# Sharing tokens, weights and identities between two phases of a decoder layer, priming semaphores from five engines, and placing expert steps and weight loads anew

**Profile.** How to read it: one execution, slowest core, us unless ns; L and a number is a source line. 1 busy time by engine, 2 the same in 40 slices (tenths; PEclk the granted TensorE clock), 3 DMA queues, 4 the chain that set the end, 5 groups by cost and what they waited for, 6 DMA issues and landing times.

```text
span 1209.6 us, 14064 instructions
## 1 busy us (share of the span) xinstructions
PE 1049.6 (87%) x4920; PEld 824.9 (68%) x4920; DVE 704.0 (58%) x1151; ACT 404.3 (33%) x623; POOL 282.0 (23%) x239
## 2 busy tenths in 40 slices
PE   3899999999698405899969799997799998999997
PEld 2677777777576303677747677875677776778885
DVE  4545746566586715567654685772675866455542
ACT  4232424332243212253434143433225434322221
POOL 3245555555141200101132200131110113200022
PEclk9899999999898657899999899998899999999998
DMA  6113433523200044053363043437014436134421
GB/s 235 42 63 107 148 129 114 197 89 150 92 18 1 0 171 175 5 191 142 120 243 114 26 142 117 149 130 269 18 56 175 144 132 245 27 118 147 161 97 61
DMA packets 48544, 144.03 MB, mean 119 GB/s; under 512 B 3544, under 2 KB 14808, under 8 KB 42848
## 3 DMA queue, kind: packets, MB, share of 16 engines
q1 hardware_dynamic: 29408, 119.83, 27.3%
q10 hardware_dynamic: 19072, 23.35, 6.0%
HBM read 115.78 MB, written 27.39 MB: 118 GB/s over the span
## 4 chain that ended last, share of the span: by engine, by line
PE 39%; DVE 11%; issue 6%; DMA 3%; ACT 2%; POOL 2%; SPq 0%; DVEq 0%; ACTq 0%; POOLq 0%
PE f_h L115 7%; PE f_h L116 7%; PE f_h L117 7%; PE f_h L2154 3%; DMA f_down_raw<-in_down_stream 2%; PE f_y L115 2%; PE f_y L116 2%; PE f_y L117 2%; DVE f_q_mem L1917 2%; DVE f_work L1897 1%; PE f_y L2346 1%; DVE f_work L1889 1%; POOL f_down_lo L1491 1%; DVE f_row_max L1967 1%; PE f_z_sum L115 1%
## 5 line engine op out<-in xcount | busy, mean ns | idle before, releaser
L115 PE MATMUL f_h<-f_xT_hi,f_up 128*128 128x512 f32 x352 | 139.9, 398 | 0.2 <-issue 0.2
L116 PE MATMUL f_h<-f_xT_hi,f_up 128*128 128x512 f32 x352 | 138.3, 393 | 0.0
L117 PE MATMUL f_h<-f_xT_lo,f_up 128*128 128x512 f32 x352 | 137.4, 390 | 0.0
L115 PE MATMUL ring<-w_hi,xT_hi 128*128 128x512 f32 x256 | 110.6, 432 | 20.0 <-DVE w_lo L725 19.9
L1491 POOL TENSOR_TENSOR f_down_lo<-f_down_raw,f_down_hi 128x512 fp32r<-128x512 f32 x44 | 60.5, 1380 | 272.9 <-ACT f_down_hi L1541 272.9
L1694 ACT ACTIVATE f_work<-f_h 128x512 f32<-128x512 f32 x88 | 52.4, 595 | 170.8 <-PE f_h L2154 117.9
L1889 DVE TENSOR_TENSOR f_work<-f_work,f_weightT 128x512 f32<-128x512 f32 x88 | 62.4, 709 | 78.7 <-ACT f_work L1694 78.7
L116 PE MATMUL ring<-w_hi,xT_lo 128*128 128x512 f32 x256 | 103.4, 404 | 0.0
L117 PE MATMUL ring<-w_lo,xT_hi 128*128 128x512 f32 x256 | 103.4, 404 | 0.0
L1897 DVE TENSOR_TENSOR f_work<-f_h,f_work 128x512 f32<-128x512 f32 x88 | 60.9, 692 | 72.8 <-PE f_h L117 67.6
L1502 POOL TENSOR_TENSOR f_we<-f_we,f_rows 128x512 f32<-128x512 f32 (+1 forms) x24 | 26.5, 1136 | 313.5 <-ACT f_rows L1621 230.3
(11 more groups left out here) (306 smaller groups left out, 2291.0 us busy)
## 6 DMA issues: line engine op xcount, KB each, us to landing
f_up<-up_scratch SPq DMA_DIRECT2D x44, 1408.0 KB, 6.2
f_x<-x_scratch SPq DMA_DIRECT2D x11, 1024.0 KB, 8.8
f_down_raw<-in_down_stream ACTq DMA_DIRECT2D x44, 256.0 KB, 3.2
w_raw<-in_up_stream SPq DMA_DIRECT2D x11, 704.0 KB, 5.1
up_scratch<-scaled_x SPq DMA_DIRECT2D x11, 704.0 KB, 3.1
up_scratch<-scaled_w SPq DMA_DIRECT2D x11, 704.0 KB, 3.5
x_tok<-in_x SPq DMA_DIRECT2D x4, 1024.0 KB, 5.6
out<-f_x SPq DMA_DIRECT2D x8, 512.0 KB, 3.0
```

The costliest lines, as they stand in the source:

```text
L115: pe.matmul(out, lhs_hi, rhs_hi, start=start, stop=False)
L116: pe.matmul(out, lhs_lo, rhs_hi, start=False, stop=False)
L117: return pe.matmul(out, lhs_hi, rhs_lo, start=False, stop=stop)
```

**Starting point.**

| | us |
|---|---|
| median of 3 runs (lowest, highest) | 1210.58 (1209.41, 1212.73) |
| the profiled execution | 1211.71 |
| its span, first to last instruction | 1209.6 |
| phase 1, from the start to the last store's issue | 429.4 |
| phase 2, from its first DMA on | 768.7 |

**Task.**

```python
x = layernorm(x + attn(x, Wq, bq, ..., Wo, bo))       # chunked linear attention, rope, elu+1, gate
x = layernorm(x + xattn(x, w1[e], w2[e]))             # one expert per sequence: int8-quantised linears
x = layernorm(x + ffn(x, gate_w, w1, w3, w2, a*, b*)) # shared MLP, 8 LoRA adapters, top 2 per token

def smooth_quant_linear(x, w):
    s = sqrt(max(amax_x, eps) / max(amax_w, eps))     # per channel: maxima over rows
    xs, ws = x / s, w * s
    x_scale, w_scale = rowmax(abs(xs)) / 127, rowmax(abs(ws)) / 127
    return round(xs / x_scale) @ round(ws / w_scale).T * x_scale * w_scale.T
def ffn(x):                                           # for every token and its two experts e
    h1 = x @ w1.T + 2 * x @ A1[e].T @ B1[e].T         # likewise h3
    return sum(we * (act @ w2.T + 2 * act @ A2[e].T @ B2[e].T))   # act = silu(h1) * h3
```

**Change tried.**

- **Shared tiles.** `tokens`, `weights`, `ident` and `ident16` are allocated once, around both phases. Phase 1 leaves the normalised x2 in `tokens`, and phase 2 transposes it from there; x2 is still stored to DRAM, by phase 2's SP, and the expert's tokens are loaded over it after that. The identity is no longer loaded again. The adapter matrices and b2T are loaded into `weights` by phase 1's SP, after the last use of its contents there.
- **Priming.** Each engine primes a fifth of the semaphores, and clears those of its fifth that phase 1 used, one by one.
- **Prologue order.** ACT and DVE split the first two transposes ahead of the adapter matrices; the first weight load is issued after them; DVE does `channel_top` ahead of `choose`.
- **Expert steps.** `first_rows` moves from before `hidden` into its tile 0, `channel_rows` to the start of tile 1. In `between`, `first_maxima` goes to PE's end, `channel_ratio` and `channel_scale` into `normalise`, `root` behind the last piece of w2.
- **Loads.** `load_weights(b+1, 0)` moves from the start of `between` to tile 9 of `hidden`. SP loads slots 1 and 2 of `up` after the expert's tokens and no longer ahead of them.

```diff
+def prime(nc, semaphores, used):
+    def part(eng, n):
+        share = sorted(semaphores[n::5], key=lambda semaphore: semaphore.num)
+        for semaphore in share:
+            if semaphore.num in used:
+                eng.sem_clear(semaphore)
+        for semaphore in share:
+            eng.sem_inc(semaphore, PRIMED)
...
-        w_raw = sb("w_raw", [P, KT, D])
+        w_raw, ident, ident16 = shared.weights, shared.ident, shared.ident16
...
-        scaled = [sb("scaled_x", [P, TT, D]), sb("scaled_w", [P, TT, D])]
+        scaled = [shared.tokens, sb("scaled_w", [P, TT, D])]
...
+            def load_firsts():
+                sp.wait_ge(w_scaled[1], PRIMED + 1)
+                for dst, source in ((shared.a_raw, a13g.rearrange("(k p) n -> p k n", p=P)), (shared.b2_raw, b2T)):
+                    sp.dma_start(dst, source).then_inc(firsts_loaded, 16)
...
                 if has_expert(b):
+                    load_firsts()
                     store_x1(b)
-                    store_x2(0)
...
+        xe, we = shared.tokens, shared.weights
...
             def prepare(b):                                   # SP
-                sp.wait_ge(consts_loaded, PRIMED + 48)
-                sp.wait_ge(x2_loaded, PRIMED + 16)
-                load_up(0)
                 tokens_transposed(0)
+                sp.wait_ge(x2_stored, PRIMED + 16)
                 load_expert_tokens(0)
-                for f in range(1, SLOTS):
+                for f in range(SLOTS):
                     load_up(f)
...
             def between(b, expert, another):                  # SP
                 if expert:
-                    for f, done in ((2, FT - 3), (0, FT - 2)):
-                        sp.wait_ge(z_done, PRIMED + tiles(b, done))
-                        load_up(f)
+                    sp.wait_ge(z_done, PRIMED + tiles(b, FT - 2))
+                    load_up(0)
                     sp.wait_ge(summed, PRIMED + TT * (b + 1))
                     load_x3(x2_dram[bass.ds(b * T, T), :])
-                    sp.wait_ge(z_done, PRIMED + tiles(b, FT - 1))
-                    load_up(1)
                     tokens_transposed(b + 1)
                     if another:
-                        sp.wait_ge(x2_stored, PRIMED + 16 * (b + 1))
+                        sp.wait_ge(x2_stored, PRIMED + 16 * (b + 2))
                         load_expert_tokens(b + 1)
+                    load_up(1)
+                    load_up(2)
...
             def prepare(b):                                   # ACT
-                load_weights(0, 0)
+                x_hi(b, 0)
+                x_hi(b, 1)
                 sc.activation(a_hi[:, :, :], a_raw, ACT.Copy).then_inc(consts_ready, 1)
                 sc.activation(b2_hi[:, :], b2_raw, ACT.Copy).then_inc(consts_ready, 1)
-                for c in range(KT):
-                    x_hi(b, c)
+                x_hi(b, 2)
+                x_hi(b, 3)
+                load_weights(0, 0)
...
-                channel_rows(b, 0)
...                                                            # ACT, hidden
+                    if expert and f == 1:
+                        channel_rows(b, 0)
...
+                    if expert and f == 9 and not (isinstance(b, int) and b == B - 2):
+                        load_weights(b + 1, 0)
...                                                            # ACT, between
-                if another:
-                    load_weights(b + 1, 0)
...
-                if another:
-                    root(b + 1, 0)
                 next_down(b, 9)
                 next_down(b, 10)
                 if another:
-                    channel_rows(b + 1, 0)
+                    root(b + 1, 0)
...                                                            # DVE, prepare
+                x_lo(b, 0)
+                x_lo(b, 1)
                 (a_lo, b2_lo)
-                for c in range(KT):
-                    x_lo(b, c)
+                x_lo(b, 2)
+                x_lo(b, 3)
+                for i in range(2):
+                    channel_top(b, 0, i)
                 choose(b)
...
-                for i in range(2):
-                    channel_top(b, 0, i)
...                                                            # DVE, normalise
+                if another:
+                    channel_ratio(b + 1, 0)
                 link = waiter(norm_step, b * 4)
...
+                if another:
+                    channel_scale(b + 1, 0)
...                                                            # PE
                 first_maxima(b)
-                first_rows(b)
...
+                    if expert and f == 0:
+                        first_rows(b)
...
                 whole_down(b, 7)
-                if another:
-                    first_maxima(b + 1)
                 whole_down(b, 8)
                 for t in range(TT):
                     down(b, FT - 2, t)
                     down(b, FT - 1, t)
-                    if t == 1 and another:
-                        first_rows(b + 1)
                     adapters_out(b, t)
+                if another:
+                    first_maxima(b + 1)
```

More of the change, by code:

```diff
@@ L8 @@
 from contextlib import ExitStack
+from dataclasses import dataclass
 import concourse.bass as bass
@@ L129, in moments, with _, attention_and_experts @@
     return dve.tensor_tensor(var_eps, part[:, :, 3], part[:, :, 4], ALU.add)
-def attention_and_experts(nc, xT, x, wT, bias_rows, bias_parts, bo, rope, head_mask, ident_in,
-                          w1, w2, up_stream, x1_dram, x2_dram, up_dram):
+def prime(nc, semaphores, used):
[6 more added lines that the diff above has]
+            eng.sem_inc(semaphore, PRIMED)
+    with nc.Block() as start:
+        @start.gpsimd
+        def _(pool):
+            part(pool, 0)
+        @start.vector
+        def _(dve):
+            part(dve, 1)
+        @start.scalar
+        def _(act):
+            part(act, 2)
+        @start.tensor
+        def _(pe):
+            part(pe, 3)
+        @start.sync
+        def _(sp):
+            part(sp, 4)
+def attention_and_experts(nc, shared, xT, x, wT, bias_rows, bias_parts, bo, rope, head_mask, ident_in,
+                          w1, w2, up_stream, a13g, b2T, x1_dram, up_dram):
     with ExitStack() as ctx:
@@ L338, in expert_tokens @@
             return (x1, act_in)[which] if i == 0 else w_raw
-        with nc.Block() as start:
-            @start.gpsimd
-            def _(pool):
-                for semaphore in primed:
-                    pool.sem_inc(semaphore, PRIMED)
+        prime(nc, primed, ())
         block = ctx.enter_context(nc.Block())
@@ L1215, with mixture @@
 EXPERTS = B - 1
-def mixture(nc, used, x1_dram, x2_dram, up_dram, w1, w2, a13g, down_stream, b2T, ident_in, descending, out_dram):
+def mixture(nc, shared, used, x1_dram, x2_dram, up_dram, w1, w2, down_stream, descending, out_dram):
     with ExitStack() as ctx:
@@ L1250, in mixture @@
         down_lo = sb("down_lo", [P, DOWNS, D], F32R)
-        x2 = sb("x2", [P, TT, D])
+        x2 = shared.tokens
         x3 = sb("x3", [P, TT, D])
@@ L1403, in tiles @@
             return b * FT + f + 1
-        with nc.Block() as start:
-            @start.gpsimd
-            def _(pool):
-                pool.sem_clear(used)
-                for semaphore in primed:
-                    pool.sem_inc(semaphore, PRIMED)
+        prime(nc, primed, used)
         block = ctx.enter_context(nc.Block())
@@ L1600, in load_weights @@
                     sc.wait_ge(q_ready, PRIMED + 6 * b + 4)
-                elif not (isinstance(b, int) and b == 0):
+                elif isinstance(b, int) and b == 0:
+                    sc.wait_ge(consts_ready, PRIMED + 5)
+                else:
                     sc.wait_ge(q_ready, PRIMED + 6 * b)
@@ L2079, in z_split, with normalise @@
                     .then_inc(z_lo_ready, 1)
-            def normalise(b, expert):
+            def normalise(b, expert, another):
                 dve.wait_ge(x3_loaded, PRIMED + 32 * b + (32 if expert else 16))
@@ L2111, in between @@
                         channel_top(b + 1, 0, i)
-                    channel_ratio(b + 1, 0)
-                    channel_scale(b + 1, 0)
-                normalise(b, expert)
+                normalise(b, expert, another)
             batches(dve, prepare, hidden, between)
```

77 lines of the change are left out of this document (35 added, 42 removed).

**Effect.** Run time went down by 5.0%.

The changed kernel takes 1150.32 us (median of 4 runs, 1149.44 to 1151.13) against 1209.99 for the kernel before (1208.6 to 1212.73): a ratio of 0.950, 95% interval 0.948 to 0.952. The forecast was 1150. Its sum is met, but two of its terms are wrong by 8 to 9 us each, with opposite signs. The profiled execution has a span of 1148.7 us, 60.9 less than before.

A forecast was written before the change was run, and what follows sets the result against it. PE, busy for 87% of the span, was taken as bound by chains where it stands still. Terms -6.1 - 13.8 - 14.2 - 39.4 + 12.6 = -60.9 us gave 1150 us; range 1137 to 1168.

The forecast's parts named there:

- Step 1: Priming before phase 1: shared among five engines, it takes 2.4 us in place of 8.5, -6.1 us.
- The rival that the semaphores set the pace: Priming: the semaphores, not POOL's sequencer, set the 82 ns, so sharing does not help: 1166 us, chance 0.07.
- Step 2: Between the phases: PE starts at 433.2 instead of 446.99, since identity and x2 lie in SBUF, -13.8 us.
- Step 3: Prologue from PE's first transpose to `choose`: no change, 0, with bounds -3 and +6.2 us.
- DVE is held: Prologue: `choose` comes 6.2 us later, behind maxima whose loads share the engines with three of `up`: 1156 us, chance 0.15.
- Step 4: Prologue from `choose` to PE's first product of `hidden`: reductions, ratio and root no longer hold it up, -14.2 us.
- Step 5: End of batches 0 and 1: moved weight load and removed waits for the maxima give 20.5 + 18.9, -39.4 us.
- Batch 2 as the model: Ends of batches 0 and 1: expected to match batch 2's 51.15 us, from 71.6 and 70.1.
- two loads of `up` leave the stretch: End of batches 0 and 1: these loads come back after the transposes; no separate gain was priced.
- late piece 3 is not the weight load's doing: End of batches 0 and 1: other loads delay the piece as much, its 7.5 us stay in both: 1165, chance 0.10.
- Step 6: What comes back: `first_rows`, `first_maxima`, queueing behind DVE, and POOL's scaling beside DVE in tile 1, +12.6 us.
- the contention: Tile 1 of `hidden`: POOL's `scale_weights` slows DVE's `scale_tokens` beside it, +3.0 us, bounds 0 and 6.6.

The follow-up runs named there:

- e5: The kernel of e1 with semaphores primed by four engines, PE left out, instead of five: 1137.57 us, ratio 0.939.
- e4: The changed kernel with both sets of semaphores primed by GpSimd alone: 1163.85 us, ratio 0.959.
- e1: The changed kernel with SP's three prologue loads of `up` held until the first expert's weights have landed: 1141.66 us, ratio 0.942.
- e7: The changed kernel with the first expert steps back where they stood, prologue included, the weight load staying at tile 9: 1171.99 us, ratio 0.969.
- e2: The changed kernel with DVE's prologue maximum over the weights put behind the choice and the masks, loads unchanged: 1144.44 us, ratio 0.944.
- e3: The changed kernel with the next expert's weight load again first in `between` instead of at tile 9: 1160.71 us, ratio 0.958.
- e9: The changed kernel with the edits of e3 and e7 together, weight load and expert steps both back: 1186.35 us, ratio 0.980.
- e12: The changed kernel with weight load, expert steps and SP's order of the `up`, x3 and token loads all back: 1191.07 us, ratio 0.983.
- e11: The changed kernel with only SP's loads at the batch ends back in their old order: 1153.41 us, ratio 0.951.
- e10: The changed kernel with GpSimd's four products of `scale_weights` for the first expert layer cut to one column of 512: 1147.36 us, ratio 0.948.
- e6: The changed kernel with the eight small products of `first_rows` issued twice, with the same result: 1151.02 us, ratio 0.951.
- e8: The kernel of e4 with increments on an unread semaphore added to DVE, restoring its program's length in the changed kernel: 1157.82 us, ratio 0.956.

**Why the total was right, and two of its terms were not.**

**Step 1, priming before phase 1: right in kind, 0.8 short.** The slowest engine was put at 116 ns for an increment; PE's 21 run from 0.8 us until it is ready at 4.0, some 150 each, and SP's first load comes at 4.28 instead of near 3.5. e5 shows that PE sets the end. The rival that the semaphores set the pace falls with the 5.3 us of this block, which e4 takes back.

**Step 2: right in size.** -14.3 for -13.8; of it the priming is 3.9 (e4). Inside the block two sizes were off in opposite ways: 17 clears and 17 increments for each engine were forecast at 116 ns, and PE, the last, has 6 clears of ranges and 15 increments, these some 150 ns apart. The other 10.4 us, x2 taken from the shared tile with no load between, are read from the two traces; no run puts the load back.

**Step 3 failed: 0 was forecast, +8.6 came.** The step that failed is the landing of the weight load, taken as 7 us from rows where such loads stood beside less traffic. The text knew that three loads of `up` go out at the same time, and set against it that nothing else uses the queues; the three loads themselves were enough. This is the rival "DVE is held", beyond its bound of +6.2. e1 gives the 7 us back to the load by moving the others (7.1), and `choose` then comes 17.8 us after PE's first transpose, inside the range given (16.6 to 25.8).

**Step 4: right,** and by its mechanism: with the steps back the same stretch is 7.4 longer (e7), and with one of the two reductions behind `choose` again 6.8 (e2).

**Step 5: the sum right, the parts otherwise than told.** Batch 2 as the model gave 20.5 and 18.9; 20.8 and 19.7 came. By the experiments the 20.8 of batch 0 are 10.4 for the expert steps (e7) and 6.4 for the weight load (e3), which add up to what both cost together, 17.0 (e9), and 3.5 for SP's order of its loads in the company of the other two (e12 less e9, one execution of each). That last part was counted to the weight load, or not at all: "two loads of `up` leave the stretch" stood in the text as a thing that does no harm. In batch 1 the first two cost 16.8 together and SP's order nothing, so 2.9 of its 19.7 stay open; the likeliest cause is the one load named at e12. The rival "late piece 3 is not the weight load's doing" is a third right: of the 7.7 us by which the piece came earlier in batch 0, the load alone accounts for 4.8 (e3), and the loads of `up` count only while it stands ahead (e11), and then in batch 0 alone (e12).

**Step 6 failed: +12.6 was forecast, +4.7 came.** Hidden layer 0 grew by 1.4 us, "next 1" and hidden layer 1 together by 2.0, "next 2" and hidden layer 2 by 1.4. Of these 4.7 the contention is 3.2 (e10), where 3.0 were forecast. The mis-sized term is what PE and DVE had to do besides, `first_rows` above all: 6.3, 2.1 and 1.2 were forecast, and 1.6 are left. The price of `first_rows` was about right: its 16 rows take 1.95 us in the changed kernel. But it was booked as if PE had no pause there. From 465 to 515 us PE waits 1.5 us for DVE's activations without it (e7, L2169), and 0.2 with it and hardly any scaling (e10, L2171), and the hidden layer takes 119.8 and 120.0 us: the first set is nearly free. A second set adds 0.6 to 0.9 (e6), no more than executions differ, so a share of the 4.7 may be chance too.

For this the prediction weighed a rule of the Trainium skill, "SBUF — State Buffer", section "SBUF: two separate sides", which would have made the contention 6.6. The trace agrees that the two hold each other up, DVE in one instruction (1.57 us for 0.69) and GpSimd in its four (7.24 for 5.02); e10 prices the whole at 3.2, about half of that.

So the time fell where it was forecast to. That 1150 was met to 0.3 us is luck, though: of what was to come back, 8 us less came, while the prologue lost 8.6 that were not in the sum, and phase 1 was 1.9 longer in the one execution that was profiled.

**What to carry to other kernels.**

A load that another engine waits for should be issued when little else is in flight, or the other loads held until it has landed, as in e1: its landing time in an old trace is that of the old company. Price a moved step by what the engine was doing at the new place; PE's products in a stretch where PE waits anyway cost a fraction of their duration. When a sum comes out right, compare it term by term all the same: here an edit of one line, found that way, was worth 9 us.

**What the runs showed of the hardware.**

- The weights, 1.05 MB, took 18.6 us beside 4.2 MB of `up` and 7.1 without (e1), with a rate of 420 GB/s from 440 to 450 us. SP began to issue its loads only 0.8 us ahead. Of the 2162 packets from 430 to 475 us, 386 are of 8 KB and more (2162 - 1776; three loads of `up` in 11 KB rows are 384), while the weights are 528 smaller ones, nearly all of 2 KB. In those 10 us the two queues moved 341 and 344 packets, but 3.48 and 0.70 MB. The Trainium skill, "DMA: Bandwidth & Descriptors", section "Queues, rings and completion order", says that an engine takes turns between the queues, one packet at a time (its packet holds several descriptors; whether the trace's is the same is not shown). With even turns the queue with the small packets moves a fraction of the bytes, and 528 of them outlast 386: by that rule the weights end after all of `up`. The trace agrees: the packets are even, and the weights landed at 453.8, the last load of `up` at 453.4. No run here varied the packet size.
- Increments follow each other at about 150 ns on PE (21 from 0.8 to 3.9 us in the changed kernel) and 82 on GpSimd, although each lasts 51 and 17 ns.
- DVE's pause at the start of its loop's second turn was 3.55 us or 0.56, by 44 instructions less or more far ahead of the loop (e4, e8), and cost 4.9 us. An edit that only changes the length of a program can thus move a time by 0.4%.
- Phase 1, which the eleven kernels named at e4 share but for who primes ahead of it, took between 413.5 and 417.0 us in one execution of each, and a hidden layer differs by up to 1 us (e6). A difference of that size in one execution need not be the effect of an edit.
